# First layer of a routed sequence kernel on one core: expert numbers packed in words, routing after tile 3, eight scatters of half 0 in a row

## Chip, core and metric

The kernel runs on one core of one Trainium2 chip. The metric is the device time of one execution in microseconds (us). Its engines are named as in the profile: PE (TensorE) for matmuls, PEld for its weight loads, DVE (VectorE), ACT (ScalarE), POOL (GpSimd), and SP (SyncE), which here only issues DMA transfers. Each engine runs its own instructions in order and waits for the others by semaphores.

## What is computed

Four layers on x of 32 samples x 32 tokens x 128 numbers; all arithmetic is float32. Cut to what matters:

```python
# L0: every sample has an expert number; 8 experts, 512 wide
h = gelu(x @ Wi[e] + bi[e]); r = h @ Wo[e] + bo[e] + x
x = layernorm(r, eps=1e-12) * gamma[e] + beta[e]
# L1: pairs of columns are turned by the sample's two angles theta, phi
# L2: layer norm (1e-5), normalised again over a sample's tokens (1e-8),
#     scaled and shifted by a small "style" network (with a softplus);
#     router: 8 experts, the best 2 of each token, gates from a softmax
x = x + sum_of_two(gate * (relu(h @ W1[e] + b1[e]) @ W2[e] + b2[e]))
# L3: time-conditioned layer norm, attention (16 heads, bias, mask), feed-forward
```

## The kernel before

The 1024 token rows are 8 tiles of 128 rows (4 samples each). In the first layer PE does three things for each tile t: `l0_up` (a one-hot matmul that adds the bias from a table, then four samples' matmuls with their own expert weights), `l0_turn` (four transpositions of the gelu's output) and `l0_down` (a one-hot matmul that brings bias, gamma and beta, then 16 small matmuls). ACT does the gelu ahead of the turn and a copy (`h_fm`) behind it. Between them PE runs `keep_busy`, 4 + 3 + 3 matmuls of the identity with itself into a bank that is overwritten next; their results are not used. The PE loop (L1580 to L1595) takes the tiles strictly one after the other.

DVE (L1047 to L1067) takes tile t's result: `residual` adds x and takes statistics, POOL's `row_norm` raises the variance to the power -0.5 (two instructions), `residual_norm` normalises and applies gamma and beta, `rotate` turns the pairs and takes statistics again, POOL powers again, `rotate_norm` writes `nrm_tm`. PE's `l2_turn` transposes it.

When tiles 0 to 3 (half 0) are through, routing of half 0 begins between the later tiles: `layer_scale` (ACT), `center` (DVE), `squares` (ACT), `token_variance` (DVE), a power over 16 columns (`token_norm`, POOL), `affine_rows` (DVE, writes `hf`), `logits` (PE), `choose_first`, `choose_second` (DVE), `ranks`, `base` (PE), `count_blocks`, `places` (DVE, writes the slot numbers `place_u`), `experts` (DVE, writes each block's expert number). `rows_out` (ACT) copies the token rows; POOL's `spread` scatters them to their slots in HBM, eight indirect DMAs, four of them after tile 6's and four after tile 7's powers (L475 to L485). `gathered(0)` on SP reads the slots back, PE turns them (`gather_turn`), ACT copies, and the first expert block (`moe_up(0)`) starts. Each half has 15 blocks; half 1 is routed while half 0's blocks run.

The order is written out by hand for every engine. SP issues, for each tile, four expert numbers' reads and then four `wi` and four `wo` loads of 256 KB (L354 to L362), each set waiting for `o_done` of the tile whose buffers it takes; then `late` and `mask`, then for each expert block two loads (`weights`, L368), with `gathered(0)` behind two blocks' loads (L403). ACT starts with a DMA that fills the slots' rows in HBM with zeros (L582), then the angles' sine, the time embedding, the style network and the table's copy (L598).

## Time and profile before

| what | us |
|---|---|
| median of three timed runs | 251.38 (250.13 to 253.34) |
| the profiled execution | 249.19 |
| its span | 247.4 |
| PE busy | 190.6 |
| DVE, ACT, POOL busy | 115.6, 108.5, 117.2 |

The profiled execution is one of its own beside the three timed ones; its span runs from the first to the last instruction, and its own time is 1.8 us longer than the span. "Busy" counts an engine's instructions without the waits between them. Matmuls overlap one another, so the busy time of PE says little on how much work there is. The order of the waits, in the chain and in the timelines, says more.

### The profile page before, as it was taken

The numbers are of one execution on the slowest core, as the hardware profiler recorded it, in microseconds if no ns is written. First come the engines' busy times: TensorE is split into PE (matmuls) and PEld (weight loads), VectorE is DVE, ScalarE is ACT, GpSimd is POOL, SyncE is SP. The second block draws the span as 40 slices with busy tenths as digits, with TensorE's granted clock in tenths as the row PEclk, the third lists the DMA queues.
The fourth block names the chain that finished last, engine by engine and source line by source line (L and its number), as shares of the span: only waits on it lengthen the run. The fifth ranks groups of instructions, "written<-read, shape, count | busy, mean of one in ns | idle before, by whom it ended". The sixth has DMA issues, their size and how long they took to land.

```text
span 247.4 us, 5098 instructions
## 1 busy us (share of the span) xinstructions
PE 190.6 (77%) x1706; PEld 158.6 (64%) x1706; DVE 115.6 (47%) x377; ACT 108.5 (44%) x297; POOL 117.2 (47%) x151
## 2 busy tenths in 40 slices
PE   1699979993999401899999899399773379469995
PEld 1477656662676201799989799399662159445784
DVE  1550555574735351342530065871039787863250
ACT  2355511130030320547456576249964064945452
POOL 4000132226104566048877799899956534721120
PEclk9999999998597955599999999889998557955999
DMA  6999999999400705999888995970012000000011
GB/s 186 207 348 405 402 382 350 319 305 321 166 3 0 212 25 139 377 363 391 296 256 233 312 353 170 317 260 32 32 36 85 0 3 1 0 3 3 0 44 45
DMA packets 28860, 45.64 MB, mean 184 GB/s; under 512 B 3226, under 2 KB 11418, under 8 KB 28578
## 3 DMA queue, kind: packets, MB, share of 16 engines
q1 hardware_dynamic: 25426, 41.30, 49.3%
q0 software_dynamic: 1472, 3.03, 3.4%
q10 hardware_dynamic: 1936, 0.99, 2.4%
q8 instruction: 14, 0.23, 0.4%
q14 instruction: 12, 0.10, 0.1%
HBM read 40.76 MB, written 4.54 MB: 183 GB/s over the span
## 4 chain that ended last, share of the span: by engine, by line
PE 46%; DVE 16%; ACT 12%; POOL 11%; issue 8%; DMA 6%; SPq 0%; DVEq 0%; POOLq 0%; ACTq 0%
PE bank L1259 41%; POOL y_rows L472 3%; POOL xg_rows L460 3%; ACT hid L660 3%; ACT vb L697 2%; DVE rows_tm L1099 2%; ACT kx L686 2%; POOL rstd L439 2%; DMA early<-in_early 2%; DMA xg<-xg_rows 1%; DMA y_rows<-eo,back_u 1%; POOL sums L439 1%; PE bank L1328 1%; DVE sc L1127 1%; DVE x_t L1120 1%
## 5 line engine op out<-in xcount | busy, mean ns | idle before, releaser
L660 ACT ACTIVATE hid<-bank,b_col 128x128 f32<-128x128 f32 x120 | 34.2, 369 | 26.6 <-PE bank L1259 26.4
L472 POOL DMA_INDIRECT y_rows<-eo,back_u x30 | 29.7, 991 | 19.1 <-ACT eo L669 12.4
L1259 PE MATMUL bank<-l_w,hid 128*128 128x128 f32 x240 | 33.4, 283 | 6.8 <-DVE eo L1093 4.0
L1259 PE MATMUL bank<-xg_t,l_w 128*128 128x128 f32 x240 | 34.2, 290 | 1.4 <-ACT xg_t L649 1.4
L1259 PEld LDWEIGHTS bank<-l_w,hid 128*128 128x128 f32 x240 | 29.9, 196 | 8.1 <-issue 4.2
L1259 PEld LDWEIGHTS bank<-xg_t,l_w 128*128 128x128 f32 x240 | 31.2, 204 | 2.3 <-ACT xg_t L649 2.0
L438 POOL TENSOR_SCALAR veps<-stat 128x1 f32<-128x1 f32 x16 | 3.5, 222 | 59.4 <-DVE stat L877 59.3
L1259 PE MATMUL bank<-early 128*128 128x128 f32 x154 | 25.5, 310 | 5.4 <-DMA early<-in_early 5.4
L1259 PEld LDWEIGHTS bank<-early 128*128 128x128 f32 x154 | 22.2, 219 | 11.6 <-issue 6.1
L613 ACT ACTIVATE gel<-bank 128x512 f32<-128x512 f32 x8 | 4.8, 595 | 37.4 <-PE bank L1259 37.3
L460 POOL DMA_INDIRECT xg_rows<-hfx,place_u x16 | 16.1, 1008 | 4.7 <-issue 4.7
L438 POOL TENSOR_SCALAR veps_l<-stat 128x1 f32<-128x1 f32 x16 | 3.5, 221 | 22.2 <-DVE stat L1159 20.0
L1093 DVE COPY eo<-bank 128x128 f32<-128x128 f32 x15 | 4.3, 289 | 17.9 <-PE bank L1259 17.8
L1421 PE MATMUL bank<-early,xg 128*128 128x128 f32 x30 | 5.6, 315 | 8.7 <-DMA xg<-xg_rows 8.7
L1012 DVE SCALAR_TENSOR_TENSOR back<-xg,spare 128x15 f32<-128x15 f32 x2 | 0.4, 178 | 24.6 <-DMA xg<-xg_rows 24.6
L686 ACT ACTIVATE kx<-bank,qkv_bias 32x128 f32<-32x128 f32 x32 | 11.4, 356 | 0.3
L522 POOL TENSOR_TENSOR qx<-q_s,late 128x512 f32<-128x512 f32 x8 | 8.4, 1047 | 5.7 <-ACT q_s L679 3.2
L1259 PE MATMUL bank<-l_w,x_t 128*32 128x512 f32 x64 | 10.4, 727 | 0.0
L495 POOL TENSOR_TENSOR bias<-bias,mask_f 128x512 f32<-128x512 f32 x8 | 10.2, 1278 | 0.2
L529 POOL TENSOR_TENSOR sc<-sc,smax 128x512 f32<-128x512 f32 x8 | 8.4, 1047 | 3.9 <-DVE smax L1135 3.9
L697 ACT ACTIVATE vb<-bank 32x128 f32<-32x128 f32 x32 | 8.6, 268 | 3.7 <-PE bank L1259 3.0
L1259 PE MATMUL bank<-h_t,late 128*128 128x256 f32 (+1 forms) x24 | 9.7, 520 | 0.7 <-ACT h_t L713 0.5
(216 smaller groups left out, 395.4 us busy)
## 6 DMA issues: line engine op xcount, KB each, us to landing
l_w<-in_w SPq DMA_DIRECT2D x60, 256.0 KB, 4.3
l_w<-in_wi SPq DMA_DIRECT2D x32, 256.0 KB, 5.4
l_w<-in_wo SPq DMA_DIRECT2D x32, 256.0 KB, 5.9
bias<-in_fside SPq DMA_DIRECT2D x1, 2048.0 KB, 11.1
xg<-xg_rows SPq DMA_DIRECT2D x2, 709.5 KB, 6.4
late<-in_late SPq DMA_DIRECT2D x1, 1026.0 KB, 8.3
yk<-y_rows SPq DMA_DIRECT2D x8, 128.0 KB, 2.3
xg_rows<-xg ACTq DMA_DIRECT2D x1, 967.5 KB, 16.5
```

Of the source, the lines that this page charges most:

```text
L438: link(pool.tensor_scalar(shifted[:, 0:n], in_, eps, None, ALU.add))
L439: pool.tensor_tensor(out, shifted[:, 0:n], minus_half[:, 0:n], ALU.pow).then_inc(ready, 1)
L460: pool.indirect_dma_start(xg_d[:, :], bass.IndirectOffsetOnAxis(ap=place_u[:, i:i + 1], axis=0), hfx[:, i // 4, i % 4, :], None).then_inc( ...
L472: pool.indirect_dma_start(y_d[hv][:, :], bass.IndirectOffsetOnAxis(ap=back_u[:, hv, k:k + 1], axis=0), eo[:, g % EO, :], None).then_inc(d_ ...
L495: pool.tensor_tensor(a, a, by_sample(mask_f[:, hv * HALF:(hv + 1) * HALF]), ALU.add).then_inc(bias_ready, 1)
L522: pool.tensor_tensor(qx[:, t % 4, :, :, :], by_sample(q_s[:, t % 4, :]).unsqueeze(2).broadcast_to(shape), lt("head").unsqueeze(1).unsqueez ...
L529: pool.tensor_tensor(a, a, per_sample(smax[:, t, :]), ALU.subtract).then_inc(sub_ready, 1)
L660: act.activation(hid[:, g % HID, w], bank[HID_BANK[g % 2]][:, w], ACT.Relu, bias=b1_col[:, hv, c, k:k + 1]).then_inc(relu_ready, 1)
L686: ins = act.activation(kx[f, t % 4, hg, :], qk[f, at + P:at + 2 * P], ACT.Identity, bias=qkv_bias[f, 1:2])
L697: act.activation(out[:, j, :, :, f], ps[S * j:S * (j + 1), :, :, f], ACT.Copy).then_inc(v_ready, 1)
L1259: return pe.matmul(out, lhsT, rhs, start=start, stop=stop)
L1421: ins = pe.transpose(bank[XG_BANK][:, i * P:(i + 1) * P], xg[:, j * XG + i, 0:D], ident)
```

## The change

First layer. The `keep_busy` matmuls are gone. PE's loop is shifted by one: `l0_up(t + 1)` is issued before `l0_turn(t)`. Gamma and beta of all tiles are produced once, at the start, by eight matmuls, and four ACT copies keep them in SBUF (`gb`). x is added by a matmul of x with the identity in `l0_down`; the load of `rows_tm` is gone. DVE takes statistics straight from PSUM, scales by gamma while POOL computes the power (`residual_scale`), and applies the power and beta in one instruction. DVE packs four expert numbers of a tile, each times 512, into one integer (`words`); SP reads one word for each tile and takes the numbers out by shifting. SP's loads are ordered `wi` of tile t + 1, `wo` of tile t; `wi` waits for `h_done` instead of `o_done`. The zero fill moves behind ACT's copy of tile 6 and goes row by partition. The table's copy is ACT's first instruction; the softplus, the time embedding and the ada matmuls move back.

Routing. DVE's order behind tile 3 is written out; `choose_first` and `choose_second` follow one another, and `experts` is split. PE takes tile 7's turn and down-projection behind the logits, with `ranks` behind them. POOL issues half 0's eight scatters in a row, ahead of `turned_norm(6)`, `row_norm(7)` and `turned_norm(7)`. SP issues the loads of eight expert blocks ahead of `gathered(0)`, before two.

```diff
...
+            sp.dma_start(table_raw[:, :], tables_d).then_inc(d_table, 16)
             sp.dma_start(x_t[:, :], x_t_d).then_inc(d_xt, 16)
-            sp.dma_start(table_raw[:, :], tables_d).then_inc(d_table, 16)
             sp.wait_ge(d_ids, 16)
+            def l0_wi(b, e):
+                sp.dma_start(l0_w[:, b % WSLOTS, 0:F], wi_d[:, bass.ds(e, F)]).then_inc(d_wi[b // J % TSLOTS], 16)
+            def l0_wo(b, e):
+                sp.dma_start(l0_w[:, b % WSLOTS, F:2 * F], wo_d[:, bass.ds(e, F)]).then_inc(d_wo[b // J % TSLOTS], 16)
+            def of_word(t):
+                word = sp.value_load(words[0:1, t:t + 1], min_val=0, max_val=F * (E ** J - 1))
+                return [(word >> (DIGIT * j)) & (F * (E - 1)) for j in range(J)]
+            experts = []
+            for j in range(J):
+                experts.append(sp.value_load(ids[0:1, j:j + 1], min_val=0, max_val=E - 1) * F)
+                l0_wi(j, experts[j])
+            sp.wait_ge(words_ready, 1)
             for t in range(T):
-                if t * J >= WSLOTS:
-                    sp.wait_ge(o_done, t - WSLOTS // J + 1)
-                tile = range(t * J, (t + 1) * J)
-                experts = [sp.value_load(ids[0:1, b:b + 1], min_val=0, max_val=E - 1) for b in tile]
-                for b, e in zip(tile, experts):
-                    sp.dma_start(l0_w[:, b % WSLOTS, 0:F], wi_d[:, bass.ds(e * F, F)]).then_inc(d_wi[t % TSLOTS], 16)
-                for b, e in zip(tile, experts):
-                    sp.dma_start(l0_w[:, b % WSLOTS, F:2 * F], wo_d[:, bass.ds(e * F, F)]).then_inc(d_wo[t % TSLOTS], 16)
-                if t == 0:
-                    sp.dma_start(rows_tm[:, :, :], x_tm_d).then_inc(d_xtm, 16)
+                last = experts
+                if t + 1 < T:
+                    experts = of_word(t + 1)
+                    if t + 1 >= TSLOTS:
+                        sp.wait_ge(h_done, t + 2 - TSLOTS)
+                    for j in range(J):
+                        l0_wi((t + 1) * J + j, experts[j])
+                if t >= TSLOTS:
+                    sp.wait_ge(o_done, t + 1 - TSLOTS)
+                for j in range(J):
+                    l0_wo(t * J + j, last[j])
...
-                if g == 2:
+                if g == MSLOTS:
                     gathered(0)
-                if g == MSLOTS:
                     sp.wait_ge(o_done, T)
...
-            for t in range(T):
-                row_norm(t, 0)
-                row_norm(t, 1)
-                if t == 4:
-                    token_norm(0)
-                if t == T - 2:
-                    for i in range(4):
-                        spread(0, i)
-            for i in range(4, TOPK * 4):
+            for t in range(5):
+                row_norm(t)
+                turned_norm(t)
+            token_norm(0)
+            row_norm(5)
+            turned_norm(5)
+            row_norm(6)
+            for i in range(TOPK * 4):
                 spread(0, i)
+            turned_norm(6)
+            row_norm(7)
+            turned_norm(7)
             token_norm(1)
...
-            act.wait_ge(xg_zeroed, 1)
-            act.dma_start(xg_d.rearrange("(b p) d -> p b d", p=P), xg[:, :, :]).then_inc(d_zero, 16)
-            act.wait_ge(angles_ready, 1)
-            act.activation(trig[:, :], ang[:, 0, :], ACT.Sin).then_inc(trig_ready, 1)
-            act.wait_ge(trig_ready, 1)
-            act.activation(time_emb[:, :], trig[:, 0:B], ACT.Silu).then_inc(time_ready, 1)
+            act.wait_ge(d_table, 16)
+            act.activation(table[:, :], table_raw[:, :], ACT.Copy).then_inc(table_hi_ready, 1)
...
+            def fresh_rows():
+                act.wait_ge(xg_zeroed, 1)
+                act.dma_start(xg_d.rearrange("(p b) d -> p b d", p=P), xg[:, :, :]).then_inc(d_zero, 16)
...
+            gelu(0)
+            gamma_beta(0)
+            gamma_beta(1)
+            style_hidden()
+            gelu(1)
+            gamma_beta(2)
+            gamma_beta(3)
+            h_copy(0)
+            gelu(2)
+            h_copy(1)
+            softplus()
+            for t in range(2, 5):
+                gelu(t + 1)
+                h_copy(t)
+            layer_scale(0)
+            gelu(6)
+            squares(0)
+            h_copy(5)
+            gelu(7)
+            h_copy(6)
+            fresh_rows()
+            rows_out(0)
+            h_copy(7)
             router_exp(0)
+            time_embedding()
             layer_scale(1)
             squares(1)
...
+            dve.tensor_scalar(subj[:, :], ids_f[0:B, B:2 * B], small("sample_row", B), None,
+                              ALU.is_equal).then_inc(subj_ready, 1)
+            link(dve.tensor_tensor(digits[:, :], ids_f[:, 0:B], small("digit"), ALU.mult))
+            link(dve.tensor_reduce(words_f[:, :], digits[:, :].rearrange("p (t j) -> p t j", j=J), AX.X, ALU.add))
+            dve.tensor_copy(words[:, :], words_f[:, :]).then_inc(words_ready, 1)
...
             def residual(t):
-                o = bank[O_BANK[t % 2]]
+                o, own = bank[O_BANK[t % 2]], stat[:, t % 2, 0, :]
                 dve.wait_ge(o_done, t + 1)
-                link(dve.tensor_tensor(row[:, :], o[:, 0:D], rows_tm[:, t, :], ALU.add))
-                row_stats(row[:, :], 0)
+                link(dve.bn_stats(own[:, 0:6], o[:, 0:D]))
+                then(dve.bn_aggr(own[:, 6:8], own[:, 0:6]), var_ready, t + 1)
+            def residual_scale(t):
+                dve.wait_ge(front_kept, t // 2 + 2)
+                dve.scalar_tensor_tensor(row[:, t % 2, :], bank[O_BANK[t % 2]][:, 0:D], stat[:, t % 2, 0, 6:7], gb[:, t, 0, :],
+                                         ALU.subtract, ALU.mult).then_inc(o_read, 1)
             def residual_norm(t):
-                o = bank[O_BANK[t % 2]]
-                link(normalised(row[:, :], row[:, :], 0, 2 * t + 1))
-                link(dve.tensor_tensor(row[:, :], row[:, :], o[:, 2 * D:3 * D], ALU.mult))
-                then(dve.tensor_tensor(row[:, :], row[:, :], o[:, 3 * D:4 * D], ALU.add), o_read, t + 1)
+                own = row[:, t % 2, :]
+                dve.wait_ge(o_read, t + 1)
+                dve.wait_ge(rstd_ready, t + 1)
+                link(dve.scalar_tensor_tensor(own, own, rstd[:, t % 2, 0:1], gb[:, t, 1, :], ALU.mult, ALU.add))
...
-            for t in range(T):
+            link(dve.tensor_copy(rot_c[:, :, :], bank[6][:, 0:8 * T].rearrange("p (t c) -> p t c", c=8)))
...
+            for t in range(4):
                 residual(t)
-                if t == 4:
-                    center(0)
-                if t == 5:
-                    choose_first(0)
-                if t == 6:
-                    places(0)
+                residual_scale(t)
                 residual_norm(t)
                 rotate(t)
-                if t == 4:
-                    token_variance(0)
-                if t == 5:
-                    choose_second(0)
-                if t == 6:
-                    experts(0)
                 rotate_norm(t)
-                if t == 4:
-                    affine_rows(0)
-                if t == 5:
-                    count_blocks(0)
+            residual(4)
+            residual_scale(4)
+            center(0)
+            residual_norm(4)
+            rotate(4)
+            scale_rows()
+            token_variance(0)
+            residual(5)
+            residual_scale(5)
+            rotate_norm(4)
+            affine_rows(0)
+            residual_norm(5)
+            rotate(5)
+            choose_first(0)
+            choose_second(0)
+            residual(6)
+            residual_scale(6)
+            count_blocks(0)
+            residual_norm(6)
+            places(0)
+            experts_in(0)
+            rotate(6)
+            residual(7)
+            residual_scale(7)
+            rotate_norm(5)
+            experts_out(0)
+            residual_norm(7)
+            rotate_norm(6)
+            rotate(7)
+            rotate_norm(7)
             center(1)
             gates(0)
             token_variance(1)
+            time_rows()
             ways_back(0)
...
+            def gamma_beta(i):
+                for t in (2 * i, 2 * i + 1):
+                    at = t % 2 * 2 * D
+                    ins = mm(bank[2 + i][:, at:at + 2 * D], onehot[:, t * P:(t + 1) * P], table[:, F + 2 * D:F + 4 * D])
+                ins.then_inc(front_done, 1)
...
             def l0_up(t):
...
                 if t >= 2:
                     pe.wait_ge(gel_ready, t - 1)
                 out = bank[H_BANK[t % 2]][:, :]
-                if t:
-                    keep_busy(out, FILL_DOWN)
                 mm(out, onehot[:, t * P:(t + 1) * P], table[:, 0:F], True, False)
                 pe.wait_ge(d_wi[t % TSLOTS], 16 * J * (t // TSLOTS + 1))
                 for j in range(J):
...
             def l0_turn(t):
                 if t >= 2:
                     pe.wait_ge(h_fm_ready, t - 1)
-                elif t:
-                    pe.wait_ge(setup_done, 1)
-                keep_busy(bank[T_BANK[t % 2]], FILL_UP)
+                else:
+                    pe.wait_ge(front_kept, t + 2)
                 pe.wait_ge(gel_ready, t + 1)
                 for c in range(C):
                     ins = pe.transpose(bank[T_BANK[t % 2]][:, c * P:(c + 1) * P], gel[:, t % 2, c * P:(c + 1) * P], ident)
...
                 o = bank[O_BANK[t % 2]]
-                if t == 0:
-                    pe.wait_ge(consts_ready, 1)
-                elif t == 1:
-                    pe.wait_ge(b1_rows_ready, 1)
+                if t >= 2:
+                    pe.wait_ge(o_read, t - 1)
                 else:
-                    pe.wait_ge(o_read, t - 1)
-                keep_busy(o, FILL_TURN)
+                    pe.wait_ge(front_kept, t + 4)
+                mm(o[:, 0:D], onehot[:, t * P:(t + 1) * P], table[:, F:F + D], True, False)
+                mm(o[:, 0:D], x_t[:, t * P:(t + 1) * P], ident, False, False)
+                pe.wait_ge(d_wo[t % TSLOTS], 16 * J * (t // TSLOTS + 1))
                 pe.wait_ge(h_fm_ready, t + 1)
...
-            for t in range(T):
-                l0_up(t)
-                if t == 6:
-                    hf_turn(0)
-                if t == 7:
-                    block_experts(0)
+            l0_up(0)
+            gamma_beta(0)
+            gamma_beta(1)
+            pe.wait_ge(hyp_ready, 3)
+            mm(b7[0:64, 96:128], small("sty_w1"), hyp[:, 2, :]).then_inc(hyp_done, 1)
+            pe.wait_ge(rot_row_ready, 1)
+            pe.wait_ge(of_sample_ready, 1)
+            rotation(0, 1, 2, 3)
+            l0_up(1)
+            gamma_beta(2)
+            pe.wait_ge(consts_ready, 1)
+            gamma_beta(3)
+            pe.wait_ge(hyp_ready, 4)
+            mm(b7[:, 128:160], small("sty_w2", 64, 0, P), hyp[0:64, 3, :])
+            mm(b7[:, 160:192], small("sty_w2", 64, P, P), hyp[0:64, 3, :]).then_inc(hyp_done, 1)
+            l0_turn(0)
+            rotation(4, 5, 6, 7)
+            l0_down(0)
+            for t in range(1, 7):
+                l0_up(t + 1)
                 l0_turn(t)
                 l0_down(t)
-                if t >= 1:
+                if t <= 4:
                     l2_turn(t - 1)
-                if t == 5:
-                    logits(0)
-                if t == 6:
-                    ranks(0)
-                    base(0)
-            l2_turn(T - 1)
+            logits(0)
+            l2_turn(4)
+            hf_turn(0)
+            l0_turn(7)
+            l0_down(7)
+            ranks(0)
+            base(0)
+            block_experts(0)
+            l2_turn(5)
+            l2_turn(6)
+            l2_turn(7)
+            ada()
```

## Rows read from the trace of the kernel before

**Rows 1.** Page: first line; a costly group (count, busy us, mean ns, idle).

```profile
span 247.4 us, 5098 instructions
...
L460 POOL DMA_INDIRECT xg_rows<-hfx,place_u x16 | 16.1, 1008 | 4.7 <-issue 4.7
```

**Rows 2.** The chain of waits: start us, length us, what.

```profile
8.59 0.65 DVE onehot L837
...
95.12 2.96 DMA xg<-xg_rows
```

**Rows 3.** Timeline, PE, first layer: start us, length us, line, operation, count.

```profile
38.53 1.06 PE L1259 MATMUL bank<-early 128*128 128x128 f32 x8
...
39.95 1.06 PE L1259 MATMUL bank<-l_w,x_t 128*32 128x512 f32 x8
...
41.73 0.66 PE L1328 MATMUL bank<-early,gel 128*128 128x128 f32 x4
...
43.51 1.08 PE L1259 MATMUL bank<-l_w,h_fm 128*32 128x128 f32 x32
...
44.68 1.06 PE L1259 MATMUL bank<-early 128*128 128x128 f32 x8
```

**Rows 4.** Timeline, DVE: tile 1, tile 3's last row; in brackets the wait before.

```profile
32.42 0.29 DVE L876 BATCH_NORM_STATS2 stat<-row 128x6 f32<-128x128 f32 x1
...
33.99 0.35 DVE L883 TENSOR_SCALAR row<-row,stat,rstd 128x128 f32<-128x128 f32 x1 [1.07 <-POOL rstd L439]
...
35.02 0.29 DVE L904 TENSOR_TENSOR rows_tm<-row,rot_c 128x128 f32<-128x128 f32 x1
...
37.51 0.35 DVE L883 TENSOR_SCALAR nrm_tm<-rows_tm,stat,rstd 128x128 f32<-128x128 f32 x1 [1.06 <-POOL rstd L439]
...
50.08 0.35 DVE L883 TENSOR_SCALAR nrm_tm<-rows_tm,stat,rstd 128x128 f32<-128x128 f32 x1 [1.06 <-POOL rstd L439]
```

**Rows 5.** Timeline, all engines, the front.

```profile
17.04 0.79 PE L1259 MATMUL bank<-table,onehot 40*128 40x512 f32 x1
...
21.07 1.06 PE L1328 MATMUL bank<-early,gel 128*128 128x128 f32 x4
...
26.32 0.29 DVE L889 TENSOR_TENSOR row<-bank,rows_tm 128x128 f32<-128x128 f32 x1
```

**Rows 6.** Timeline, PE, routing and the first expert block.

```profile
61.56 1.88 PE L1259 MATMUL bank<-early,hf 128*128 128x8 f32 x8 [4.01 <-DVE hf L936]
...
66.00 1.67 PE L1259 MATMUL bank<-l_w,x_t 128*32 128x512 f32 x8
...
71.74 0.35 PE L1259 MATMUL bank<-ones,chosen 128*8 128x1 f32 x8
...
99.93 3.78 PE L1259 MATMUL bank<-xg_t,l_w 128*128 128x128 f32 x16 [0.69 <-ACT xg_t L649]
```

**Rows 7.** Timeline, DVE, routing.

```profile
63.47 0.19 DVE L953 COPY lg<-bank 128x32 f32<-128x32 f32 x1 [1.22 <-PE bank L1259]
...
64.82 0.19 DVE L956 SCALAR_TENSOR_TENSOR lg_rest<-sel,lg 128x32 f32<-128x32 f32 x1
...
74.67 0.17 DVE L982 CAST place_u<-place_f 128x8 uint32<-128x8 f32 x1
```

**Rows 8.** Timeline, ACT, the two copies of half 0's rows.

```profile
68.28 1.09 ACT L633 ACTIVATE hfx<-bank 128x512 f32<-128x512 f32 x2
```

**Rows 9.** Timeline, SP: DMA issues, first layer and expert blocks.

```profile
33.36 1.88 SPq L360 DMA_DIRECT2D l_w<-in_wi  x4
...
80.25 0.34 SPq L378 DMA_DIRECT2D l_w<-in_w  x1
...
81.84 0.33 SPq L378 DMA_DIRECT2D l_w<-in_w  x1
```

**Rows 10.** Stretches: us; busy PE, PEld, DVE, ACT, POOL; PEclk, DMA, GB/s.

```profile
74.00:75.00 1.00, 1.00 (x8) 1.00 (x6) 0.77 (x5) 0.00 (x0) 0.65 (x2) 0.55 0.00 0
...
180.00:184.00 4.00, 2.81 (x25) 2.64 (x24) 0.71 (x3) 3.43 (x13) 2.37 (x3) 1.00 0.11 37
```

More of the change, by code:

```diff
@@ L132, in build @@
         turned = sb("turned", [P, D])
[L133 removed]
+        row = sb("row", [P, 2, D])
         rot_c = sb("rot_c", [P, T, 8])
@@ L433, in _, with power @@
             link(pool.memset(minus_half[:, :], -0.5))
-            def power(out, in_, eps, ready, shifted=veps):
+            def power(out, in_, eps, ready, shifted):
                 n = in_.shape[1]
```

147 lines of the change are left out of this document (66 added, 81 removed).

## Prediction

> **What bounds the kernel now.** I read the page first. The span is 247.4 us, and the profiled execution took 249.19 us, so 1.8 us lie around the span [rows 1]. That execution is 2.2 us under the median of the three timed runs (251.38). My sum is made against 249.19, and the 2.2 us are put back at the end.
>
> Then the chain of waits. Up to the gather it runs through the first layer and the routing of half 0; after the gather lands (95.12 + 2.96 us, [rows 2]) TensorE starts the expert blocks at 99.93 us [rows 6]. From there on the change leaves the order of PE, DVE and POOL alone, so whatever it moves that one instruction by is what it is worth. The question is therefore only: when does the first expert matmul start?
>
> I cut the way there into four stretches, each read from the timelines. (a) The front, up to the first residual on DVE, at 26.32 us [rows 5]. (b) Four tiles, to the end of tile 3's normalised rows at 50.08 + 0.35 = 50.43 us [rows 4], 24.1 us. (c) Routing, to the slot numbers at 74.67 + 0.17 = 74.84 us [rows 7], 24.4 us. (d) Eight scatters, the gather and the first turn, to 99.93 us, 25.1 us.
>
> In (b) PE repeats itself every 44.68 - 38.53 = 6.15 us without a gap; four of the ten fillers of a tile take 1.06 us [rows 3], so ten take some 2.6 us. DVE is nearly as long: 5.4 us from the statistics to the end of the normalised rows and 0.3 for the addition ahead of them, of which 1.07 + 1.06 us are waits for POOL's two powers [rows 4]. So removing PE time alone would stop at DVE; the change shortens both.
>
> **(a) The front: 26.0 instead of 26.3 us.** The first up-projection starts at 17.04 us [rows 5] because the table copy stands behind six small ScalarE steps. Now it is ScalarE's first instruction, and the packed numbers, the angles, the one-hot (ended 8.59 + 0.65 = 9.24 us [rows 2]) and the table's split follow one another on DVE. I add some 1 us for the four new DVE instructions: the first up-projection starts near 11 us. Gained at first: 6 us. But much of the setup now lies between up-projection 0 and down-projection 0: eight gamma/beta matmuls (each half as wide as the table matmul of 0.79 us [rows 5], 3.2 us for all), eight rotations and three style matmuls (0.27 us each at the pace of the turn's four [rows 5], twice that if small ones pay double; I take 5 us for the eleven), up-projection 1 (0.79 + 1.67 = 2.5 us at the low clock [rows 5, 6]), a turn (1.06 us [rows 5]) and the down-projection. All of it at the low clock that ends at 11 + 2.5 + 3.2 + 5 + 2.5 + 1.1 + 3.1 = 28.4 us, the last term for the copy's wait, two small matmuls and the down-projection; with the high clock from up-projection 1 on, near 24.6; with it from the start, near 22. I take 26.0. DVE no longer waits for the softplus there, which now sits after tile 1's copy on ScalarE, hidden behind tile 0's and 1's DVE work.
>
> **(b) Four tiles: 19.2 instead of 24.1 us.** New DVE tile: statistics to power's answer 33.99 - 32.42 = 1.57 (the scaling by gamma runs inside that wait), normalise with beta 0.35, rotate, statistics and second power 37.51 - 35.02 = 2.49, normalise 0.35: 4.76, say 4.8 us [rows 4]. The addition of x is gone to PE as an identity matmul (about a quarter of the fillers' 1.06 for four, so 0.26 us), the two instructions on gamma and beta to one. PE at the high clock: 1.5 us up (its table matmul fills the 0.4 us between the fillers and the 1.06 us row), 0.66 turn, 0.3 table and identity, 1.08 down [rows 3], a transposition 0.3 (a turn is four of them), and a wait of half a us for the copy: 4.4 us, just under DVE. SP issues four loads in 1.88 us [rows 9] and reads one word where it read four numbers: some 4.8 us a tile, level with DVE. So DVE sets the pace, 4 x 4.8 = 19.2 us. The 512 KB load of rows_tm and the zero fill leave this stretch; I give nothing for them, since the loads are not what ends last. New waits here: SP's on the words (all later loads stand behind it, ready at about 6 us, costs nothing), and PE's on the kept gamma/beta banks (turn 0 and down 0 stand behind them; counted in (a)).
>
> **(c) Routing: 20.5 instead of 24.4 us.** Up to the routing rows nothing is shorter: they are ready 11.1 us after the normalised rows, through the same centre, squares and the power over 16 columns; logits start at 61.56 [rows 6]. Logits take 1.9 us at the low clock; DVE meanwhile does tile 5's rotation. First choice 64.82 + 0.19 - 63.47 = 1.54 us [rows 7], second, now right behind it, six steps of that pitch: 1.3 us. On PE the route matmuls stand behind turn and down of tile 7, and these behind ScalarE's two row copies (1.09 us [rows 8]) and tile 7's copy (half of that): with four transpositions (0.66) and the down-projection (1.08) [rows 3], and the handing over, some 4 us after the logits are read, thus 11.1 + 1.9 + 0.2 + 4 = 17.2 us. From the first route matmul to the slot numbers it is 74.84 - 71.74 = 3.1 us [rows 6, 7]. Sum 20.3; 20.5 with some of it at the low clock, 24 if all of it is and tile 6's down-projection comes late.
>
> **(d) Scatters and gather: 22.0 instead of 25.1 us.** One scatter costs (16.1 + 4.7) / 16 = 1.30 us [rows 1]. Eight in a row end 10.4 us after the slot numbers, and the last lands near 13. Today they wait for tile 6's rotation, are split by tile 7's powers, and the gather starts 20.3 us after the numbers. But SP now puts eight expert loads ahead of the gather, at 81.84 - 80.25 = 1.59 us a pair [rows 9]. The first is issued 5.4 us after the slot numbers today; one normalisation shorter, say 4.1. So the gather is issued at 4.1 + 8 x 1.59 - 0.7 = 16.1 us, and the scatters' gain beyond that is lost on SP. It lands 2.96 us later [rows 2] or, behind loads in flight, some 4; turn and copy bring it to 22.0. Behind the scatters stand tile 6's and 7's powers, so DVE's last two tiles, PE's last transpositions and the ada matmuls, which precede the gather's turn on PE: by the same pitches they end at about 17.5 us, 2.5 us of cover. If the scatters outgrow it, each us costs one. The seven loads already landed gain nothing in the expert stage, where PE is busy without a break anyway.
>
> **Sum.** 0.3 + 4.9 + 3.9 + 3.1 = 12.2 us; 249.19 - 12.2 = 237.0; as a median, 239.2, so 239.
>
> **The rivals.** *The low clock.* The fillers went; whether the clock stays up without them is open. Against it: at 180 to 184 us PE was busy 2.81 of 4 us and the granted clock was 1.00. For it: at 74 to 75 us it was 0.55, hard behind a stretch of down-projection and small route matmuls in which PE counted as busy [rows 10]. [...] Its price: up 2.5, turn 1.06, transposition 0.5, the copy's wait 0.7, small matmuls 0.7, and a down-projection that no row shows at the low clock, 1.08 to 2.16 us; in the ratio of the up's 1.67 to 1.06 it is 1.7. That makes 7 us less some overlap, 6.7 a tile: stretch (b) ends at 28.4 + 3 x 6.7 + 4.8 = 53.3 us, (c) takes 23.9, (d) 22.0: the first expert matmul at 99.2 us. The median would be 250.7, no change.
>
> *PE serial at the low clock: slower.* The same place with the upper bounds, nothing overlapped: 2.5 + 1.06 + 0.5 + 1.35 for copy and hand-over + 0.75 + 2.16 = 8.3 us a tile. (b) ends at 28.4 + 3 x 8.3 + 4.8 = 58.1, and as tiles 5 and 6 also come later the logits wait for them: (c) 27.1. The expert blocks start at 107.2, the median is 258.7. Between 6.7 and 8.3 it goes linearly; above 7.8 us a tile it is slower by over 2%.
>
> *Cold in part.* One or two spells, 4 to 8 us: 243 to 247.
>
> *High clock from the first up-projection:* (a) at 22 us: 235.
>
> **How the numbers follow.** 2% is 5.0 us, about what a measurement of this kernel can tell from no change. Forecast with its early variant 0.70 (own range 233 to 244), in part cold 0.07, low clock 0.14, serial 0.09. Of the part-cold chance 0.05 lies under 246.4 us and 0.02 above. So faster 0.75, same 0.16, slower 0.09. The range 231 to 252 leaves out the serial case and a tenth for what I have not seen.
>
> **What would show it.** Right: first residual near 26 us; DVE's tiles 4.8 us apart with PE waiting for nrm_tm; granted clock 1.00 and table matmuls of 0.5 us from about 20 us on; slot numbers near 66 us; eight scatters 1.3 us apart; the gather issued by SP some 16 us behind them, right after eight pairs of loads; first expert matmul near 88 us and everything after it shifted alike. Wrong: table matmuls of 0.79 us in the middle of the layer; a PE without gaps at over 6 us a tile; the gather's turn waiting for DVE instead of the DMA; or an expert stage of another length.

## The result and the profile after

The changed kernel takes 239.45 us (median of 4, 239.34 to 241.11) beside 250.75 us for the kernel before on the same chip. The ratio is 0.955, with a 95% interval of 0.946 to 0.964: faster. Forecast were 239.0 us and a range of 231 to 252. The profiled execution took 239.38 us, where the sum had said 237.0; its span is 237.6. Later runs were made on several chips, so each is given with its ratio to runs of the kernel before on its own chip; the profiles are compared in us. The medians below take in every execution, the ratios leave out those that are over 1.5% above the fastest of their kernel.

The page of after: the span, and the granted clock in 40 slices of 5.94 us (tenths).

```profile
span 237.6 us, 4847 instructions
...
PEclk9999999999775555999999999799996558956999
```

Timeline of after, PE, from the front into the first layer (start us, length us, line, operation, count):

```profile
10.89 0.76 PE L1338 MATMUL bank<-table,onehot 40*128 40x512 f32 x1 [0.79 <-DVE table L897]
...
14.95 1.87 PE L1338 MATMUL bank<-rot_row,of_sample 32*128 32x8 f32 x8
...
27.01 0.79 PE L1338 MATMUL bank<-table,onehot 40*128 40x512 f32 x1
...
33.90 0.49 PE L1338 MATMUL bank<-table,onehot 40*128 40x512 f32 x1
...
48.04 0.33 PE L1421 MATMUL bank<-early,nrm_tm 128*128 128x128 f32 x1 [0.50 <-DVE nrm_tm L965]
```

Timeline of after, DVE: the first residual's statistics, tile 1's, its first wait for POOL, tile 2's statistics, tile 3's rows, the slot numbers.

```profile
27.22 0.30 DVE L928 BATCH_NORM_STATS2 stat<-bank 128x6 f32<-128x128 f32 x1 [2.87 <-PE bank L1338]
...
33.78 0.30 DVE L928 BATCH_NORM_STATS2 stat<-bank 128x6 f32<-128x128 f32 x1 [1.66 <-PE bank L1338]
...
35.35 0.35 DVE L942 SCALAR_TENSOR_TENSOR row<-row,rstd,gb 128x128 f32<-128x128 f32 x1 [0.67 <-POOL rstd L457]
...
38.49 0.29 DVE L928 BATCH_NORM_STATS2 stat<-bank 128x6 f32<-128x128 f32 x1
...
47.64 0.35 DVE L965 TENSOR_SCALAR nrm_tm<-rows_tm,stat,rstd 128x128 f32<-128x128 f32 x1 [1.05 <-POOL rstd L457]
...
67.61 0.17 DVE L1034 CAST place_u<-place_f 128x8 uint32<-128x8 f32 x1
```

Timelines of after, POOL, SP and then PE: two of the eight scatters, the first expert load, the gather's issue, the gather's turn, the first expert matmul.

```profile
70.18 0.96 POOL L483 DMA_INDIRECT xg_rows<-hfx,place_u  x1 [0.30 <-issue]
71.45 0.96 POOL L483 DMA_INDIRECT xg_rows<-hfx,place_u  x1 [0.31 <-issue]
...
71.36 0.34 SPq L397 DMA_DIRECT2D l_w<-in_w  x1
...
83.40 0.42 SPq L407 DMA_DIRECT2D xg<-xg_rows  x1
...
88.38 1.11 PE L1489 MATMUL bank<-early,xg 128*128 128x128 f32 x4 [2.93 <-DMA xg<-xg_rows]
...
90.19 3.78 PE L1338 MATMUL bank<-xg_t,l_w 128*128 128x128 f32 x16 [0.69 <-ACT xg_t L684]
```

The four stretches end here at 27.22, 47.64 + 0.35 = 47.99, 67.61 + 0.17 = 67.78 and 90.19 us, all read from these lines:

| stretch | before, us | forecast | after |
|---|---|---|---|
| (a) to the first residual | 26.3 | 26.0 | 27.2 |
| (b) to tile 3's normalised rows | 24.1 | 19.2 | 20.8 |
| (c) to the slot numbers | 24.4 | 20.5 | 19.8 |
| (d) to the first expert matmul | 25.1 | 22.0 | 22.4 |
| from there to the end of the span | 147.5 | 147.5 | 147.4 |

So the change gained 9.7 us ahead of the experts [rows 6] where 12.2 were forecast, and nothing behind them. What is missing is in (a) and (b): 1.2 and 1.6 us; (c) gave 0.7 more, (d) 0.4 less.

### The profile page after: what moved, and what is told of

It is laid out like the page before. It is cut to its first block, busy times and chain, and to the rows that moved or that the text cites. A ratio compares the mean times of both kernels' runs of the same rounds, so it can differ in the third digit from the quotient of the medians.

```text
span 237.6 us, 4847 instructions
## 1 busy us (share of the span) xinstructions
PE 179.1 (75%) x1578; PEld 145.4 (61%) x1578; DVE 111.4 (47%) x364; ACT 112.8 (47%) x303; POOL 117.0 (49%) x151
## 4 chain that ended last, share of the span: by engine, by line
PE 42%; DVE 19%; ACT 11%; issue 9%; POOL 8%; DMA 6%; SPq 4%; DVEq 0%; ACTq 0%
PE bank L1338 38%; POOL y_rows L495 3%; ACT hid L695 3%; ACT vb L732 2%; DVE rows_tm L1178 2%; DMA xg<-xg_rows 2%; ACT kx L721 2%; POOL rstd L457 2%; DMA early<-in_early 2%; SPq L396 2%; SPq L398 1%; SPq L397 1%; DMA y_rows<-eo,back_u 1%; POOL sums L457 1%; PE bank L1398 1%
## 5 line engine op out<-in xcount | busy, mean ns | idle before, releaser
L695 ACT ACTIVATE hid<-bank,b_col 128x128 f32<-128x128 f32 x120 | 34.1, 369 | 25.3 <-PE bank L1338 25.1
L456 POOL TENSOR_SCALAR veps_l<-stat 128x1 f32<-128x1 f32 x16 | 3.5, 220 | 22.4 <-DVE stat L1238 20.2
L1421 PE MATMUL bank<-early,nrm_tm 128*128 128x128 f32 x8 | 3.1, 382 | 14.7 <-DVE nrm_tm L965 14.7
L1338 PE MATMUL bank<-l_w,h_fm 128*32 128x128 f32 x256 | 10.9, 323 | 1.5 <-ACT h_fm L766 1.2
L654 ACT ACTIVATE cen<-bank,early 128x512 f32<-128x512 f32 x2 | 1.6, 777 | 20.9 <-PE bank L1421 20.9
L1421 PEld LDWEIGHTS bank<-early,nrm_tm 128*128 128x128 f32 x8 | 1.3, 166 | 16.6 <-DVE nrm_tm L965 16.2
L1338 PE MATMUL bank<-l_w,x_t 128*32 128x512 f32 x64 | 11.1, 776 | 0.0
L1338 PE MATMUL bank<-table,onehot 40*128 40x512 f32 (+2 forms) x24 | 10.3, 479 | 0.8 <-DVE table L897 0.8
```

Of the source, the lines that this page charges most:

```text
L456: link(pool.tensor_scalar(shifted[:, 0:n], in_, eps, None, ALU.add))
L695: act.activation(hid[:, g % HID, w], bank[HID_BANK[g % 2]][:, w], ACT.Relu, bias=b1_col[:, hv, c, k:k + 1]).then_inc(relu_ready, 1)
L1338: return pe.matmul(out, lhsT, rhs, start=start, stop=stop)
```

## The experiments

Runs are also named by the start of their labels, e4 for e4_up_behind_down. Two theories stood at the start. Mine: the first layer's pace comes from VectorE once the clock is up; the part lost in (a) and (b) is a clock that rose later than I took; the gather waits for SP. The rivals: without fillers the clock is at risk throughout, or the layer's loads set the pace, or the scatters themselves hold the gather.

**The fillers alone.** Was TensorE's time the bound of the kernel before?

```diff
-FILL_UP, FILL_TURN, FILL_DOWN = 3, 3, 4
+FILL_UP, FILL_TURN, FILL_DOWN = 0, 0, 0      # in the kernel before
```

> The kernel before with its fillers left out (all ten of a tile set to none), nothing else. Theory (without the fillers, VectorE's 5.7 us and the low clock of the front bound a tile): the clock rises later than 22 us, tiles 0 and 1 are some 7 us apart, later ones 5.7 to 6, so 0 to 2 us longer or shorter than before, 248 to 252. Rival A (the fillers' 2.6 us a tile were the bound): first expert block 8 us earlier, 241. Rival B (the clock stays low throughout): 6.7 to 8.3 us a tile, 252 to 258.

258.15 us, ratio 1.020 (1.013 to 1.027): slower by 1.3 to 2.7%, as rival B said; my own theory fell. Timeline, PE, one tile of this kernel:

```profile
36.44 1.09 PE L1328 MATMUL bank<-early,gel 128*128 128x128 f32 x4 [0.81 <-ACT gel L613]
38.30 0.76 PE L1259 MATMUL bank<-table,onehot 40*128 40x512 f32 x1 [0.78 <-ACT h_fm L734]
39.00 1.94 PE L1259 MATMUL bank<-l_w,h_fm 128*32 128x128 f32 x32
...
47.29 1.94 PE L1259 MATMUL bank<-l_w,h_fm 128*32 128x128 f32 x32
```

A down-projection every 8.29 us where the kernel before needs 6.15 [rows 3]: 1.94 us for it instead of 1.08, 1.09 for the turn instead of 0.66. Without the fillers TensorE waits 0.8 us twice a tile, and the low-clock lengths last from the front through the whole layer: the clock isn't lost here, it never comes up. In the kernel before, the fillers were no waste.

**The order alone.** Why can the changed kernel leave them out? It computes the next tile's up-projection between activation and turn. This run takes that back and nothing else.

```diff
 for t in range(1, 7):
-    l0_up(t + 1)
     l0_turn(t)
     l0_down(t)
     if t <= 4:
         l2_turn(t - 1)
+    l0_up(t + 1)      # and gelu(t) ahead of h_copy(t) on ScalarE
```

> The changed kernel with TensorE's order of a tile turned back to turn, down, next up (ScalarE's order to match), so that TensorE again waits twice a tile, for the activation and for the copy, about 0.8 us each as in e5_before_no_fill; no fillers, all else as changed. Theory (what lets the fillers go is the new order: the next up-projection fills the waits, and the clock holds on it): the clock stays low through the first layer, table matmuls of 0.79 us throughout, a tile takes 7 to 8.3 us, the whole is 10 to 20 us longer, 250 to 260. Rival (the clock comes from the matmuls' number, not the gaps; the first layer rises to the high clock after the front as before): a tile of 5 to 5.6 us, 241 to 244.

The four executions took 253.35, 247.45, 240.09 and 253.40 us; a kernel that spreads over 13 us gets no ratio here. The profile is of the first:

```profile
44.55 1.08 PE L1398 MATMUL bank<-early,gel 128*128 128x128 f32 x4 [0.81 <-ACT gel L648]
...
46.70 1.94 PE L1338 MATMUL bank<-l_w,h_fm 128*32 128x128 f32 x32
...
54.58 1.94 PE L1338 MATMUL bank<-l_w,h_fm 128*32 128x128 f32 x32
...
71.69 0.49 PE L1338 MATMUL bank<-table,onehot 40*128 40x512 f32 x1
```

7.88 us a tile, low-clock lengths up to 71.7 us. So with one wait of 0.8 us a tile back, the layer ran cold in the profiled execution, and by its time in the one of 253.40; the one of 247.45 lies between. In the fourth, 240.09, it can hardly have done so, but that one left no profile. So the old order doesn't always cost the clock, but it puts it at risk. With the new order none of 46 executions, of the changed kernel and of its ten other variants below, took more than 244.1 us; 12 of them ran beside this one on its chip (237.9 to 242.1). The order is what makes it safe to drop the fillers, as far as four executions without it show.

**More work in the front.** Four identity matmuls in the front's gaps, then ten:

```diff
 mm(b7[:, 32:64], small("hyp_w1", 64), ...)
+fill(3)               # 128 x 128 identity matmuls into a free bank
 ...
 mm(b7[:, 64:96], small("hyp_w2"), ...)
+fill(1)
 ...
 l0_up(0)
+fill(3)               # e3b only
 ...
 rotation(0, 1, 2, 3)
+fill(3)               # e3b only
 l0_up(1)
```

> The changed kernel with four identity matmuls put back in the front, three behind the first and one behind the second small matmul of the hypernetwork, where TensorE was idle for 1.56 and 0.79 us. Theory (the step of my sum that was mis-sized is the clock of the front: its instructions keep their low-clock lengths until 33.9 us because the new setup matmuls are small): the clock rises earlier, if it rises before up-projection 1 the first residual comes at 22.5 to 25 us instead of 27.2, tiles 0 and 1 lie 4.7 instead of 6.56 us apart, and the whole is 3 to 6 us shorter, 233 to 236. Rival (four matmuls ahead of the sparse stretch aren't enough, or the loads of the layer, which fill the DMA queues from 6 to 52 us, set the pace): no change, 239.4, table matmuls of 0.79 us up to 27 us as before.

> As e3a_front_fill, and three identity matmuls more behind up-projection 0 and three ahead of up-projection 1: ten in all. The six stand in a stretch where TensorE has no gap, at 0.53 us each at the low clock they cost up to 3.2 us there. Theory (clock of the front): table matmul of up-projection 1 or 2 at 0.49 us instead of 0.79; the cost of the six is more than paid where the clock rises by 20 us, the whole 234 to 238. Rival (the clock rises as late as before, or the loads set the pace): 3 us slower than the changed kernel, 242.

Four: 240.66 us, 0.954 (0.950 to 0.958). Ten: 240.20, 0.950 (0.944 to 0.957). Neither is told from the changed kernel's 0.955. Four moved nothing. Tile 3's rows were turned 46.77 - 11.09 = 35.7 us behind up-projection 0's start, against 48.04 - 10.89 = 37.15 in the profile of after, which looks like a gain; but six other kernels below have after's front unchanged and show 35.6, 35.8, 35.8, 36.0, 36.2 and 37.7. By the lengths the clock rises between 28 and 31 us in all six, at 34 in after, and in the one with 37.7 (e9a_turn_first) it drops once more for part of a tile, behind a wait of 1.47 us for ScalarE's copy. So some 1.2 us of what I missed is the execution, not the kernel. The one with ten shows more of the clock in the front; timeline, PE, the first four rotations, up-projection 1 and the last four rotations:

```profile
16.37 1.05 PE L1338 MATMUL bank<-rot_row,of_sample 32*128 32x8 f32 x8
...
18.64 1.68 PE L1338 MATMUL bank<-l_w,x_t 128*32 128x512 f32 x8
...
23.14 1.87 PE L1338 MATMUL bank<-rot_row,of_sample 32*128 32x8 f32 x8
```

High-clock lengths behind the fillers from 15.4 us on, and low ones again some 4 us later, within up-projection 1 (1.68 us is between its two lengths, 1.06 and 1.93) and up to 29 us, with TensorE busy throughout.

**The gather's place on SP.**

```diff
 for g in range(NBLK):
+    if g == 2:
+        gathered(0)
     if g == MSLOTS:
-        gathered(0)
 ...
```

> The changed kernel with the gather of half 0 back behind two pairs of expert loads on SP's queue instead of eight. Theory (the eight pairs at 1.6 us hold the gather, issued at 83.40 us although the last scatter was issued at 77.76): the gather is issued when the last scatter has landed, 80 to 82 us, the first expert matmul comes 1.5 to 2.5 us earlier than 90.19 (ScalarE's squares of half 1, ending at 87.7, and TensorE's time matmuls, ending at 85.45, cap it), and the whole is as much shorter, 237 to 238, if the six loads behind the gather still land before their blocks. Rival (the scatters themselves land only at 83 us, or the loads now come too late): no change or up to 3 us slower.

236.61 us, 0.9385 (0.933 to 0.944). Timelines, DVE, SP, ACT, PE:

```profile
66.45 0.17 DVE L1035 CAST place_u<-place_f 128x8 uint32<-128x8 f32 x1
...
78.90 0.40 SPq L407 DMA_DIRECT2D xg<-xg_rows  x1
...
85.89 0.63 ACT L660 ACTIVATE sq<-cen 128x512 f32<-128x512 f32 x1 [1.48 <-DVE cen L974]
86.43 0.58 ACT L685 ACTIVATE xg_t<-bank 128x512 f32<-128x512 f32 x1
...
87.06 3.59 PE L1339 MATMUL bank<-xg_t,l_w 128*128 128x128 f32 x16 [1.86 <-ACT xg_t L685]
```

The gather is issued 78.90 instead of 83.40 us, and lands 2.8 us later instead of 4.9, as no loads are in flight ahead of it. Then it waits: its turn stands behind tile 7's transposition and the time matmuls, its copy behind the squares of half 1. Of the 6.6 us by which it lands earlier, 3.1 arrive at the first expert matmul. 1.2 us of these 3.1 are a front that rose earlier: the slot numbers were ready at 66.62 us, so the gather is issued 12.3 us behind them where after needs 15.6, and the first expert matmul comes 20.4 behind them instead of 22.4: 2.0 us are the gather's own. SP's eight pairs were the bound, and tile 7's work was next, as step (d) said.

**The scatters in a row**, taken back with SP's queue as changed and with the early gather:

```diff
 row_norm(6)
+turned_norm(6)
-for i in range(TOPK * 4):
+for i in range(4):
     spread(0, i)
-turned_norm(6)
 row_norm(7)
 turned_norm(7)
+for i in range(4, TOPK * 4):
+    spread(0, i)
```

> The changed kernel with the eight scatters split again: four behind both of tile 6's powers, four behind tile 7's. Theory (my step d: SP's eight pairs of loads hold the gather until 83.4 us, so most of the scatters' gain is lost on SP): first scatters from some 70.7 us, the last four end near 85, the gather is issued at 86 to 87 and lands faster behind finished loads; the first expert matmul moves from 90.19 to 91 to 93, the whole to 240.5 to 242.5. Rival (nothing of the row of eight arrives): 239.4. Rival (all of it arrives): 5 us or more, 244 and up.

> As e1_scatter_split, with the gather of half 0 behind two pairs of loads as in e2_gather_early (236.6 us, gather issued at 78.90). Theory (with SP's queue out of the way the scatters set the gather): the gather is issued near 85, 6 us later than in e2_gather_early, and the whole is 5 to 7 us longer than that, 241 to 243, though VectorE and TensorE are done with tile 7 earlier. Rival (tile 7's work, ScalarE's squares and TensorE's time matmuls set the first expert block, not the scatters): within 1 us of 236.6.

With SP as changed: 241.77 us, 0.956 (0.951 to 0.962); the gather is issued at 88.69 and the first expert matmul comes at 93.38, 3.2 us after the changed kernel's. The stage behind it is 1.2 us shorter in this profile, as in some others of these runs; why isn't shown. By the ratios, 0.956 and 0.955, it can't be told from the changed kernel. With the early gather: 239.28 us, 0.948 (0.944 to 0.953), against 0.9385 unsplit, with intervals that just touch. That is some 2.5 us, half of what I expected: the gather is issued 7.4 us later than in e2_gather_early, but there the landed rows lay for 4.7 us until their copy. Timelines, POOL, SP, PE of the latter:

```profile
79.68 1.09 POOL L484 DMA_INDIRECT xg_rows<-hfx,place_u  x1 [0.18 <-issue]
...
86.30 0.39 SPq L407 DMA_DIRECT2D xg<-xg_rows  x1
...
90.97 3.78 PE L1341 MATMUL bank<-xg_t,l_w 128*128 128x128 f32 x16 [0.69 <-ACT xg_t L687]
```

The slot numbers came at 68.61 us in the first, 67.43 in the second. Counted from them the first expert matmul comes 24.8 and 23.5 us behind, against 22.4 in after and 20.4 in e2_gather_early. So in the profiles the row of eight is worth 2.4 us with SP's queue as changed and 3.1 with the early gather; the timed runs bear out the second only.

**The routing.** Fillers in its waits; and, in another run, tile 7's down-projection out of its way:

```diff
+fill(6)               # e6
 logits(0)
 l2_turn(4)
+fill(2)               # e6
 hf_turn(0)
 l0_turn(7)
-l0_down(7)            # e7
 ranks(0)
+fill(1)               # e6
 base(0)
+l0_down(7)            # e7
+fill(4)               # e6
 block_experts(0)
```

> The changed kernel with thirteen identity matmuls in the waits of half 0's routing on TensorE: six ahead of the logits (1.83 us idle), two ahead of the rows' transpositions (0.58), one ahead of the block sums (0.41), four ahead of the blocks' experts (1.28). Theory (the granted clock fell to 0.50 at 61 us, and the matmuls from 60.5 to 64.6 us ran at the low clock): the clock holds through tile 7's down-projection, 1.08 us instead of 1.62, the slot numbers come 1 to 1.5 us earlier than 67.78, the whole 238 to 238.5. Rival (the clock falls as before, or the fillers stand in the way): 239.4 to 240.5.

> The changed kernel with tile 7's down-projection moved on TensorE from ahead of half 0's route matmuls to behind the block sums. Theory (my step c: the route matmuls stand behind tile 7's turn and down-projection, not behind VectorE's choices, which end at 63.13 us against 64.62 for the first route matmul): the first route matmul comes when the choices are there, 1 to 1.6 us earlier, and so do the slot numbers, the scatters and the gather; the whole 238 to 238.5. Rival (the choices, at the clock that then rules, or ScalarE's row copies set them): within 0.4 us of 239.4.

The fillers: 238.57 us, 0.9455 (0.940 to 0.951). Timelines, PE and DVE:

```profile
62.24 1.08 PE L1338 MATMUL bank<-l_w,h_fm 128*32 128x128 f32 x32 [0.65 <-ACT h_fm L766]
63.11 0.34 PE L1338 MATMUL bank<-ones,chosen 128*8 128x1 f32 x8
...
66.09 0.17 DVE L1034 CAST place_u<-place_f 128x8 uint32<-128x8 f32 x1
```

The down-projection takes 1.08 us instead of 1.62, and from the start of the last step that makes the rows for the logits (57.27 us here, 57.96 in after) to the slot numbers it is 9.0 us instead of 9.8. This profile puts 0.8 us on the fillers; the timed runs lie 0.9 us apart, their ratios 1% with intervals that overlap. But 9.8 us is only one of two cases. With the same routing and no fillers in it, three profiles (after, e2, e12) show 9.8 us and three (e1, e3a, e3b) 11.5, the clock staying low there through the route matmuls; all three with the fillers (this one, e9a, e10) show 9.0. Against the longer case the fillers are worth 2.5 us. Timeline, PE, of e3a_front_fill:

```profile
64.74 1.43 PE L1338 MATMUL bank<-chosen,ones 128*128 128x24 f32 x6
```

The moved down-projection: 238.89 us, 0.955 (0.938 to 0.972), nothing that can be told. The route matmuls did come with the choices, at 62.00 us, which ended at 61.95. But the clock was low for them: 1.43 us for six instead of 0.81. That can't be put on the move, since e1, e3a and e3b with after's order show 1.43 as well; against these, at the same clock, the move gave 2 us, 9.5 for 11.5 to the slot numbers. And what had stood behind the route matmuls now stands behind the down-projection: the blocks' experts, and with them SP's first load, come later behind the slot numbers, 71.25 - 66.22 = 5.0 us instead of 3.6. What PE gave, SP took back: the gather was issued at 83.15.

```profile
62.00 0.35 PE L1338 MATMUL bank<-ones,chosen 128*8 128x1 f32 x8 [0.72 <-DVE chosen L1013]
...
62.73 1.43 PE L1338 MATMUL bank<-chosen,ones 128*128 128x24 f32 x6
...
71.25 0.34 SPq L397 DMA_DIRECT2D l_w<-in_w  x1
```

**The experts as soon as the gather lands.**

```diff
 l2_turn(6)
+gather_turn(0, 0)
 l2_turn(7)
 ada()
-gather_turn(0, 0)     # on ScalarE gathered(0, 0) ahead of layer_scale(1)
 ...                   # and the early gather of e2, the route fillers of e6
```

> The changed kernel with e2_gather_early (236.6 us) and the fillers of e6_route_fill (238.6) together, and with the gather's turn ahead of tile 7's transposition and the time matmuls on TensorE and its copy ahead of half 1's centring on ScalarE. Theory (in e2_gather_early the gather had landed at 81.7 us and its copy stood behind ScalarE's squares until 86.43; taking it out of that queue starts the experts as soon as the gather lands): first expert matmul at 82 to 83 us instead of 87.06. Of these 4 us some come back as a wait, for half 1's logits, asked for behind block 2, can't be had before 92 us; the whole 232.5 to 235. Rival (all arrive): 231. Rival (the logits' wait takes all): 235.5.

> As e9a_turn_first, with three things more: half 1's routing two expert blocks later on TensorE and ScalarE, so that TensorE needn't wait for its logits; tile 7's down-projection behind the route matmuls as in e7_down7_behind; and identity matmuls in the front (four, as in e3a_front_fill) and in the 10 us for which TensorE waits for the scatters (fourteen). Theory: 1 us from the front, 1 from the route matmuls, 1 to 2 from the logits' wait, up to 1 from a clock that is up when the experts start: 229 to 232, faster than both kernels. Rival (half 1's later routing makes its gather late at block 15): 233 or more.

The first: 236.67 us, 0.942 (0.928 to 0.956): no better than e2_gather_early alone. Timeline, PE:

```profile
84.95 3.74 PE L1339 MATMUL bank<-xg_t,l_w 128*128 128x128 f32 x16
...
93.73 1.06 PE L1339 MATMUL bank<-early,hf 128*128 128x8 f32 x8 [2.38 <-DVE hf L989]
...
97.99 2.08 PE L1339 MATMUL bank<-xg_t,l_w 128*128 128x128 f32 x8
```

The experts start 2.1 us earlier, TensorE then waits 2.38 us for half 1's logits, the granted clock is 0.50 from 96 to 100 us, and an expert's up-projection takes 2.08 us instead of 1.06. From the first expert matmul to the end it is 150.3 us instead of 146.5 in e2_gather_early. The second, with half 1's routing two blocks later and the rest added: 235.29 us, 0.937 (0.913 to 0.962). The logits' wait is gone, first expert matmul at 83.27; but a wait of 0.78 us for another copy and a low-clock spell from 92 to 96 us remain, and the rest takes 149.7 us. It isn't told from e2_gather_early.

**The best parts together,** the early gather, the route fillers and a front of eighteen identity matmuls:

```diff
 l0_up(1)
+fill(2)               # beside the ten of e3b
 gamma_beta(2)
 ...
+fill(3)
 l0_turn(0)
 ...
+fill(3)
 rotation(4, 5, 6, 7)
```

> The changed kernel with the early gather of e2_gather_early, the route fillers of e6_route_fill, and the front's ten identity matmuls of e3b_front_fill_more plus eight more in the stretch where the clock fell again in that run: two ahead of gamma/beta 2, three ahead of tile 0's turn, three ahead of the last four rotations. [...] With the early gather (4 us) and the route fillers (1 us) the whole comes to 232.5 to 234.5. Rival (the clock falls all the same, and the eighteen fillers cost 0.3 to 0.5 us each): 236 to 240.

235.37 us, 0.9285 (0.921 to 0.936; six executions, three of them at 234.04 to 234.40). It beats the kernel before and the changed one; from e2_gather_early alone (0.9385) it isn't told, the intervals overlap. Timeline, PE, of a 236.35 us execution:

```profile
26.57 1.05 PE L1339 MATMUL bank<-rot_row,of_sample 32*128 32x8 f32 x8
...
48.56 0.33 PE L1428 MATMUL bank<-early,nrm_tm 128*128 128x128 f32 x1 [0.52 <-DVE nrm_tm L966]
...
87.93 3.78 PE L1339 MATMUL bank<-xg_t,l_w 128*128 128x128 f32 x16 [1.86 <-ACT xg_t L685]
```

Once up, at 23 us here, the clock stays up, and the last rotations take 1.05 us instead of 1.87. But it rose at 23 us, not at 15 as in e3b_front_fill_more on the same instructions, so whether the fillers hold it through the stretch from 19 us on, where it fell there, was not put to the test. Nine of the fillers ran at the low clock for 1.65 us a three, and tile 3's rows were turned 37.8 us behind up-projection 0, later than without fillers. So far as this profile shows, the gain over the changed kernel is that of the gather and the route fillers. When the clock rose in the shorter executions stays open, since none was profiled. What keeps it low in the front stays open too: no run here changed the setup matmuls themselves.

Not taken back one by one were the packed words, the kept gamma and beta, the addition of x on TensorE, the moved zero fill and the new order of the routing. What each is worth isn't shown by a run; for these the account below rests on the timelines alone.

## Why the prediction was right, step by step

**The sum** came out 2.5 us short, 9.7 for 12.2 us of the profiled span. That the median was hit to half a us is chance in part: I put 2.2 us on top for the way the profiled execution of before lay to its median, and after's lies at its own.

**(a), 26.0 for 27.2, is the mis-sized term, with (b).** The first half was right: up-projection 0 began at 10.89 us, 11 was forecast, and the setup between up 0 and down 0 is what fills the time. The step that failed is the choice of a high clock "from up-projection 1 on" or thereabouts, out of three bounds: all eight rotations took 1.87 us for four, up-projection 1 1.93, the down-projection 1.94; nothing of the front was at the high clock, and 28.4 was the bound that applied. It came to 27.2 because the eight gamma/beta matmuls took 2.2 us and not 3.2; the eleven small ones took 4.8 where I had 5. One of my signs failed with it: table matmuls of 0.5 us came at 33.9 us, not from about 20 on, though the clock column read high all the time. The 1.67 us that I had taken for an up-projection at the low clock [rows 6] spans a rise; 1.93 is its length, and the down-projection that no row showed takes 1.94.

**(b), 19.2 for 20.8.** The pace was right where the clock was: tiles 4.7 us apart (4.8 forecast), PE waiting for nrm_tm, DVE's two waits for POOL 0.67 us (behind the scaling by gamma) and 1.05. But tile 0 to 1 took 33.78 - 27.22 = 6.56 us: the low clock reached into the layer, at the 6.7 us a tile that I had set as the low-clock rival's price. My sum had none of it. As other executions with the same front rose at 28 to 31 us, some 1.2 us of this belongs to the profiled execution. The loads were not what ended last, though they moved 403 GB/s here. Waits of after, PE, 28 to 56 us (what was waited for: us in total, times, longest us):

```profile
PE bank L1421 <- DVE nrm_tm L965: 1.6, 3, 0.6
PE bank L1338 <- ACT h_fm L766: 1.2, 2, 0.9
```

No wait for a DMA is among them.

**That removing PE time alone would stop at DVE was wrong.** e5_before_no_fill shows a third thing: the clock stays low, and 6 us are lost. The two low-clock rivals, which I gave 0.23, were the right danger for a wrong reason: by e4 and e5 not the fillers' going but the waits decide. And they decide whether the clock comes up more than whether it stays: once up, the changed kernel kept it through waits of 0.3 to 0.9 us in every tile (e9a_turn_first lost it for part of one behind 1.47 us). The price of the serial rival, 8.3 us a tile, was met to the digit (8.29) by luck: e5 is another kernel, its waits were 1.59 us and not 1.35, its down-projection 1.94 and not 2.16; the changed kernel with one wait back took 7.88. The Trainium skill (TensorE: Matmul & The Clock Gate, section "Why this matters for your kernels") asks for a TensorE that is busy without a break to get the full clock, and warns of long idle gaps for keeping it. The traces don't agree: in the front of after TensorE was busy 9.00 of 9.00 us from 24 to 33 us, as it had been from 14 on, and the lengths were low until 33.6 us; and in e4 and e5 waits of some 0.8 us go with a layer that stays cold.

**(c), 20.5 for 19.8.** The route matmuls stood behind tile 7's down-projection, as said. What I got wrong is in my favour: the logits started 10.7 us behind the normalised rows and not 11.1, and took 1.06 us where I took the low clock's 1.9, with a wait of 1.83 us ahead of them and not 4.01 [rows 6]:

```profile
58.70 1.06 PE L1338 MATMUL bank<-early,hf 128*128 128x8 f32 x8 [1.83 <-DVE hf L988]
```

Of that 0.8 us only 0.35 arrived, for DVE read them at 60.29 us, behind tile 5's rotation. The clock then fell at about 61 us, as the one-us stretch of before at 74 did [rows 10]. That (c) came out this near is luck in part: in three of six profiles with this routing the way from the rows for the logits to the slot numbers is 1.7 us longer (e6_route_fill).

**(d), 22.0 for 22.4.** Scatters 1.27 us apart, the gather issued 15.6 us behind the slot numbers on the heels of eight pairs (16.1 forecast), landed 4.9 us later behind loads in flight (some 4). That SP holds part of the scatters' gain, and that tile 7's chain is next behind it, e2_gather_early showed: the gather is issued 3.3 us sooner, 2.0 of which arrive, for there are then 4.7 us between the landing and ScalarE's copy.

**The expert stage** had the same length to 0.1 us, as forecast. In the eight profiled variants that left its order alone and kept the layer warm it took 146.2 to 148.1 us, so the 0.1 is closer than such profiles agree. It grows to 150.3 once the experts start before half 1's logits can be had (e9a_turn_first).

## What to carry to other kernels

Fillers can go when real work takes their place in the waits: check the order for the waits that are left, not the busy share, before trusting a clock without them, and run the fillers' removal alone as well, for it may be a loss. When a stall ends on a queue, look which queue it is (SP's loads ahead of the gather) and what stands behind it on the next two engines before pricing its removal. The setup matmuls of this front ran at low-clock lengths to the end in every run without added fillers and in both with four, though TensorE had no gap: price such a front at the low clock until a trace shows otherwise.

## What the runs showed of the hardware

The clock column and the lengths of the records part ways early in the program. Windows of after (us; busy PE, PEld, DVE, ACT, POOL; PEclk; DMA; GB/s):

```profile
14.00:22.00 8.00, 8.00 (x35) 5.41 (x33) 0.60 (x3) 3.11 (x7) 0.00 (x0) 1.00 1.03 373
...
36.00:46.00 10.00, 8.47 (x100) 4.67 (x101) 6.09 (x26) 2.83 (x6) 3.11 (x8) 1.00 1.05 403
61.00:64.00 3.00, 3.00 (x25) 2.28 (x27) 2.62 (x14) 2.67 (x4) 0.56 (x2) 0.50 0.00 0
```

From 14 to 22 us the column says 1.00, the high level of 2.4 GHz, while a turn takes 1.11 us and four rotations 1.87; from 36 to 46 us it says 1.00 too, and a turn takes 0.66. At 0.50, from 61 to 64 us, a turn takes 1.06 us, and the same lengths return; the down-projection's 1.94 us of the front returns at 0.50 in e7_down7_behind, from 66 to 68 us. In e5_before_no_fill the column says 1.00 from 30 to 40 us as well, with 1.94 us a down-projection. In the front, then, I read the clock from the lengths; no row shows the column itself at 0.50 there. And TensorE, busy 8.00 of 8.00 us there with the setup's matmuls, stayed slow, while the layer, busy 8.47 of 10 us, stayed fast.

The same front reached the high clock between 28 and 31 us in six profiles and at 34 in one; with four fillers at 28 to 29 in both profiles, with ten at 15 and after a fall again at 29, with eighteen at 23. Two us of a profile of this kernel can be that alone, and the clock in the routing can make another 1.7.
